# Counting by runs of 100 tiles, long table rows, early gathers, and a new order of the steps in a graph kernel

## The diff under test

It changes the prologue and the order of stages in two passes.

- The count deals the 400 tile slots to four groups of partitions by runs of 100 (slot = 100 u + t) and not by four neighbours and a separate fifth. The base table in DRAM has 25 long rows; four stores write it, where eight did.
- Block 0 and block 1 are gathered ahead of the branch, from index columns that ScalarE now copies. The destination work of VectorE stands ahead of the one-hot arrays, and these are built as one `lo_hots` and then four pieces of `hi_hots`.
- The branch value is formed before the base copies of VectorE, not after them.
- First pass: `mark_last` is first in ScalarE's step.
- Second pass: TensorE does `window_gather` before `project` and `turn_h` before `look_up`; ScalarE does `root` before `turned_to_sbuf`; VectorE begins with `pick_base` (of the step's block, not of the next), `invert_root` and `shifts` (a step later than before), and ends with `residual` and the statistics.

The diff, cut to its core:

```diff
     assert -(-N // HALF) <= LO * HI and G - 1 == P // LO
-    QUADS = (NB + 3) // 4
-    GROUPS = NB + 1 + QUADS
+    GROUPS = G * (NB // 4 + 1)
+    assert G * (NB + 1) <= 4 * GROUPS
     SLOTS = 4 * GROUPS
...
         n = (1 if short(i, s) else G) * LO
-        return base_dram.rearrange("(b h g) l -> b h (g l)", h=LO, g=G)[2 * i + s, 0:HI, 0:n]
+        return base_dram.rearrange("h (b w) -> b h w", w=G * LO)[2 * i + s, :, 0:n]
 
     col = lambda a: a.rearrange("(n o) -> n o", o=1)
...
     rows_dram = nc.dram_tensor("rows_dram", [3, NB + 1, BLK], fp16, kind="Internal").ap()
-    base_dram = nc.dram_tensor("base_dram", [4 * QUADS * LO * G, LO], fp16, kind="Internal").ap()
+    base_dram = nc.dram_tensor("base_dram", [HI, SLOTS * LO], fp16, kind="Internal").ap()
     h_dram = nc.dram_tensor("h_dram", [N, D], fp32, kind="Internal").ap()
     plan_dram = nc.dram_tensor("plan_dram", [NB + 1, ENTRY], i32, kind="Internal").ap()
...
-        STORES = 8
+        STORES = 4
...
         ROUNDS = -(-GROUPS // 8)
-        HALVES = 4 * 8 * (ROUNDS // 2)
+        PIECE = GROUPS // 4
+        assert PIECE * 4 == GROUPS
         CHUNKS = -(-LO // LOS)
...
         def _(pool):
             nc.gpsimd.memset(ident[:, :], 1.0).then_inc(s_const, 1)
+            nc.gpsimd.iota(number_i[:, :], pattern=[[P, G]], base=0, channel_multiplier=1).then_inc(s_iota, 1)
+            pool.wait_ge(s_const, 1)
+            nc.gpsimd.affine_select(out=ident[:, :], in_=ident[:, :], compare_op=ALU.is_equal, fill=0.0,
+                                    base=0, pattern=[[-1, P]], channel_multiplier=1).then_inc(s_ident, 1)
+            nc.gpsimd.iota(count_i, pattern=[[1, WIDE * P]], base=0, channel_multiplier=0).then_inc(s_iota, 1)
+            pool.wait_ge(s_float, 1)
             nc.gpsimd.memset(after[:, :], 1.0).then_inc(s_const, 1)
             nc.gpsimd.memset(before10[:, :], 10.0).then_inc(s_const, 1)
-            nc.gpsimd.iota(number_i[:, :], pattern=[[P, G]], base=0, channel_multiplier=1).then_inc(s_iota, 1)
-            nc.gpsimd.iota(count_i, pattern=[[1, WIDE * P]], base=0, channel_multiplier=0).then_inc(s_iota, 1)
             pool.wait_ge(s_const, 3)
-            nc.gpsimd.affine_select(out=ident[:, :], in_=ident[:, :], compare_op=ALU.is_equal, fill=0.0,
-                                    base=0, pattern=[[-1, P]], channel_multiplier=1).then_inc(s_const, 1)
...
-            def gather(e, rows_of, to, i, s):
+            def gather(e, rows_of, to, i, s, first=False):
+                if to is F.got and isinstance(i, int) and 2 * i + s < 2 and not first:
+                    return
                 tiles, rows = size(i, s)
                 if to is F.got:
                     pool.wait_ge(s_get, 2 * i + s + 1)
...
-                    ).then_inc(e.got_in[s], 16)
+                    ).then_inc(s_got[s] if to is F.got else e.got_in[s], 16)
...
+            for s in range(2):
+                gather(e0, x, F.got, 0, s, True)
             pool.wait_ge(s_span, 1)
             fits = pool.value_load(span_all[0:1, 0:1], min_val=0, max_val=NT)
             with pool.If(fits < WIDE):
...
                 for k in range(2):
                     act.wait_ge(s_bases[k], (CHUNKS + 1 - k) // 2)
-                to_first = base_dram[0:(NB + 1) * LO * G, :].rearrange("(b h g) l -> g h b l", h=LO, g=G)
-                to_fifth = base_dram.rearrange("(q u h g) l -> u g h q l", u=4, h=LO, g=G)
-                for g in range(4):
-                    act.dma_start(to_first[g, 0:HI, :, :], bases16[LO * g:LO * g + HI, 0:(NB + 1) * LO]
-                                  .rearrange("h (b l) -> h b l", l=LO)).then_inc(s_table, 16)
                 for u in range(4):
-                    act.dma_start(to_fifth[u, G - 1, 0:HI, :, :], bases16[LO * u:LO * u + HI, (NB + 1) * LO:CELLS]
-                                  .rearrange("h (q l) -> h q l", l=LO)).then_inc(s_table, 16)
+                    act.dma_start(base_dram[:, u * CELLS:(u + 1) * CELLS],
+                                  bases16[LO * u:LO * u + HI, :]).then_inc(s_table, 16)
...
+            nc.scalar.copy(warm[:, :], zeros[:, 0:1])
+            for k, to in enumerate((src_col, w_col, local_col)):
+                act.wait_ge(s_turned, k + 1)
+                nc.scalar.copy(to[:, :].rearrange("p (b g) -> p g b", g=G),
+                               wide[k % 2][:, 0:G * P].rearrange("p (g b) -> p g b", g=G)[:, :, 0:NB + 1]
+                               ).then_inc(s_cols, 1)
             for u in range(ROUNDS):
                 for k in range(2):
                     take_counts(u, k)
@@ -920,12 +934,11 @@
             with act.If(fits < WIDE):
                 act.wait_ge(s_local, 48)
                 store_bases()
-                steps(act, (3, lambda *b: attr_to_sbuf(F, *b)), (1, lambda *b: messages0(F, *b)), (0, mark_last), (3, clear_sorted),
+                steps(act, (0, mark_last), (3, lambda *b: attr_to_sbuf(F, *b)), (1, lambda *b: messages0(F, *b)), (3, clear_sorted),
                       (5, clear_nodes))
                 steps(act, (AHEAD - 1, lambda *b: normalize(n0, own(*b), own(*b), *b)),
                       (0, messages1), (AHEAD + 1, hidden_to_sbuf),
-                      (AHEAD + 2, turned_to_sbuf),
-                      (AHEAD, lambda *b: root(n0, *b)))
+                      (AHEAD, lambda *b: root(n0, *b)), (AHEAD + 2, turned_to_sbuf))
...
+            def get_rows(i, s, first=False):
+
+                if isinstance(i, int) and 2 * i + s < 2 and not first:
+                    return
+                tiles, rows = size(i, s)
+                if had(i, s, 2):
+                    dve.wait_ge(s_got[s], 16 * G * i)
+                nc.vector.tensor_copy(get_col[0:rows, s, 0:tiles],
+                                      edge_cols(src_col, i, s)[0:rows, :]).then_inc(s_get, 1)
 
             dve.wait_ge(s_src, 32)
             nc.vector.tensor_copy(tile_f[0:NB + 1, BLK:2 * BLK], tile_src[0:NB + 1, :]).then_inc(s_float, 1)
...
-            nc.vector.tensor_copy(lo_slots[:, 4 * (NB + 1):SLOTS - 2], by_slot(src_i)[:, 0:NB, 4]).then_inc(s_ints, 1)
-            nc.vector.memset(lo_slots[:, SLOTS - 2:SLOTS], float(LO)).then_inc(s_ints, 1)
-            dve.wait_ge(s_iota, 2)
-            nc.vector.tensor_copy(count_lo[:, :], count_i[:, 0:LO]).then_inc(s_number, 1)
-            dve.wait_ge(s_ints, 15)
-            dve.wait_ge(s_number, 1)
-            for a, z in ((0, HALVES), (HALVES, SLOTS)):
-                nc.vector.tensor_tensor(hi_hots[:, LO * a:LO * z].rearrange("p (t h) -> p t h", h=LO),
-                                        hi_slots[:, a:z].unsqueeze(2).to_broadcast([P, z - a, LO]),
-                                        count_lo[:, :].unsqueeze(1).to_broadcast([P, z - a, LO]), ALU.is_equal)
-                for k in range(LO):
-                    ins = nc.vector.tensor_scalar(lo_hots[:, k * SLOTS + a:k * SLOTS + z], lo_slots[:, a:z], float(k), None,
-                                                  ALU.is_equal)
-                ins.then_inc(s_hots, 1)
             dve.wait_ge(s_dst, 32)
...
-            nc.vector.tensor_copy(row_16[2][0:NB + 1, :], row_rank[0:NB + 1, :]).then_inc(s_row16, 1)
-
+
+            dve.wait_ge(s_cols, 1)
+            nc.vector.tensor_copy(src_i, src_col[:, :]).then_inc(s_ints, 1)
+            nc.vector.tensor_copy(count_lo[:, :], count_i[:, 0:LO]).then_inc(s_number, 1)
+            nc.vector.tensor_scalar(no_edge[:, :], number_i[:, 0:1], float(TAIL), float(LO * HI), ALU.is_ge,
+                                    ALU.mult).then_inc(s_number, 1)
+            nc.vector.memset(hi_slots[:, NT:SLOTS], float(LO * HI)).then_inc(s_ints, 1)
+            nc.vector.memset(lo_slots[:, NT:SLOTS], float(LO)).then_inc(s_ints, 1)
+            dve.wait_ge(s_ints, 3)
+            nc.vector.tensor_scalar(rank_i, src_i, 6, None, ALU.arith_shift_right).then_inc(s_ints, 1)
+            nc.vector.tensor_scalar(part_i, src_i, 11, None, ALU.arith_shift_right).then_inc(s_ints, 1)
+            dve.wait_ge(s_ints, 5)
+            nc.vector.tensor_scalar(src_i, rank_i, LO - 1, None, ALU.bitwise_and).then_inc(s_ints, 1)
+            nc.vector.tensor_copy(hi_slots[:, 0:NT], part_i[:, 0:NT]).then_inc(s_ints, 1)
+            dve.wait_ge(s_ints, 7)
+            dve.wait_ge(s_number, 2)
+            nc.vector.tensor_tensor(hi_slots[:, NT - 1:NT], hi_slots[:, NT - 1:NT], no_edge[:, :], ALU.add).then_inc(s_ints, 1)
+            nc.vector.tensor_copy(lo_slots[:, 0:NT], src_i[:, 0:NT]).then_inc(s_ints, 1)
+            dve.wait_ge(s_ints, 9)
+            get_rows(0, 0, True)
+            get_rows(0, 1, True)
+            for k in range(LO):
+                nc.vector.tensor_scalar(lo_hots[:, k * SLOTS:(k + 1) * SLOTS], lo_slots[:, :], float(k), None, ALU.is_equal)
+            for a in range(0, GROUPS, PIECE):
+                nc.vector.tensor_tensor(
+                    hi_hots[:, P * a:P * (a + PIECE)].rearrange("p (t u h) -> p t u h", u=4, h=LO),
```

(127 more changed lines are left out.)

30 lines of the change are left out of this document (removed).

## The computation

```python
# N = 50000, D = 96; edge_index = stack([src, dst])
ea = edge_attr @ W_edge.T + b_edge
msg = relu(x[src] + ea)
aggr = segment_sum(msg, dst, N)
h = relu(((1 + eps) * x + aggr) @ W1.T + b1)
x = layernorm(x + h @ W2.T + b2)              # layer 0
out = segment_sum(edge_weight * x[dst], src, N)   # layer 1 goes the other way
x = layernorm(x + out)
```

## Where the time went without the edit

| | before |
|---|---|
| median of 3 runs | 1514.96 us (1508.14 to 1524.65) |
| the profiled execution | 1516.58 us |
| its span in the trace | 1514.7 us |
| mean granted TensorE clock | 0.812 |
| TensorE busy | 1168.1 us (77%) |
| VectorE busy | 1141.5 us (75%) |
| ScalarE busy | 803.0 us (53%) |
| GpSimd busy | 793.0 us (52%) |
| TensorE busy in 150 to 300 us, 909 to 1000 us, 1240 to 1515 us | 124.5, 81.3, 151.7 us |
| GpSimd instructions in 150 to 450 us, 909 to 1180 us | 228, 185 |

### One profiled run, no edit

One profiled execution on the slowest core, in us unless ns is written; L12 is line 12 of the kernel. 1 busy time (PEld: TensorE's weight loads), 2 busy tenths in 40 slices (PEclk: granted clock), 3 DMA queues, 4 the chain that ended last, 5 costly groups with the idle time before them and its releaser, 6 DMA issues.

```text
span 1514.7 us, 40418 instructions
## 1 busy us (share of the span) xinstructions
PE 1168.1 (77%) x8582; PEld 1017.2 (67%) x8583; DVE 1141.5 (75%) x4674; ACT 803.0 (53%) x1914; POOL 793.0 (52%) x797
## 2 busy tenths in 40 slices
PE   0638887988798788888988989899999974666654
PEld 0318787888787777767777877777777773555543
DVE  8617787888778788867677677777777746999996
ACT  0314454445444444356666566666666623777776
POOL 1027777777767666407777677776666761000000
PEclk9968788687879999969999789999999985555555
DMA  0056666666656565334444344444444316888885
GB/s 19 17 85 172 171 165 163 167 169 171 154 153 154 149 161 152 101 114 130 126 131 140 103 139 127 133 135 129 126 124 124 108 52 171 225 218 220 223 221 140
DMA packets 258029, 215.09 MB, mean 142 GB/s; under 512 B 186424, under 2 KB 236403, under 8 KB 257981
## 3 DMA queue, kind: packets, MB, share of 16 engines
q1 hardware_dynamic: 152793, 121.68, 31.0%
q10 hardware_dynamic: 80164, 54.17, 12.4%
q0 software_dynamic: 25024, 38.65, 10.7%
HBM read 121.34 MB, written 73.87 MB: 129 GB/s over the span
## 4 chain that ended last, share of the span: by engine, by line
PE 39%; DVE 20%; issue 16%; ACT 10%; DMA 6%; DVEq 4%; ACTq 3%; POOL 2%; SPq 1%; POOLq 0%
PE mid L1482 13%; PE tot_ps L1459 7%; PE tot_ps L1555 5%; DMA sorted_dram<-work,put_col 4%; PE mid L1436 4%; PE wide L1459 4%; DVE stats L1291 4%; DVE nodes L1372 3%; ACT attr_t L839 2%; ACT work L808 2%; DVE work L1193 2%; PE wide L1425 2%; DVE mv L1301 2%; ACT work L822 2%; ACT work L819 2%
## 5 line engine op out<-in xcount | busy, mean ns | idle before, releaser
L736 POOL DMA_INDIRECT sorted_dram<-work,put_col x391 | 405.4, 1037 | 222.3 <-issue 167.1
L709 POOL DMA_INDIRECT work<-in_x,get_col x391 | 381.2, 975 | 206.0 <-issue 109.1
L1482 PE MATMUL mid<-nodes,work 128*128 x1918 | 262.0, 300 | 27.2 <-issue 19.5
L1482 PEld LDWEIGHTS mid<-nodes,work 128*128 128x128 f32 x1918 | 249.1, 213 | 38.8 <-issue 38.6
L1459 PE MATMUL tot_ps<-work 128*128 128x96 f32 x1154 | 194.9, 315 | 85.5 <-ACT work L822 80.0
L1459 PEld LDWEIGHTS tot_ps<-work 128*128 128x128 f32 x1154 | 171.6, 224 | 100.1 <-DVE nodes L1178 90.5
L1523 PE MATMUL mid<-work 112*64 112x96 f32 x1564 | 146.2, 373 | 106.7 <-DVE work L1364 106.7
L856 ACT ACTIVATE nodes<-nodes,shift,rstd (+1 forms) x391 | 148.6, 455 | 130.2 <-DVE shift L1316 130.2
L1523 PEld LDWEIGHTS mid<-work 112*64 112x64 f32 x1564 | 123.3, 225 | 129.6 <-DVE work L1364 68.1
L856 ACT ACTIVATE work<-nodes,shift,rstd 128x96 f32 (+1 forms) x391 | 148.7, 455 | 34.7 <-issue 34.1
L1159 DVE TENSOR_SCALAR work<-count_up,local_col 128x512 f32<-128x512 f32 x313 | 154.7, 495 | 0.0
(11 more groups left out here) (145 smaller groups left out, 1671.7 us busy)
## 6 DMA issues: line engine op xcount, KB each, us to landing
sorted_dram<-zeros ACTq DMA_DIRECT2D x79, 424.4 KB
work<-sorted_dram SPq DMA_DIRECT2D x78, 424.4 KB, 3.8
work<-rows_dram SPq DMA_DIRECT2D x156, 160.0 KB
work<-in_edge_attr SPq DMA_DIRECT2D x78, 240.0 KB
work<-in_x SPq DMA_DIRECT2D x78, 240.0 KB
nodes<-work SPq DMA_DIRECT2D x78, 240.0 KB
out_h<-work ACTq DMA_DIRECT2D x78, 240.0 KB, 4.3
work<-in_x,get_col POOLq DMA_INDIRECT x391
```

The source lines that it names most:

```text
L709: nc.gpsimd.indirect_dma_start(to[0:rows, s, g * D:(g + 1) * D], None, rows_of, bass.IndirectOffsetOnAxis(ap=get_col[0:rows, s, g:g + 1], ...
L736: nc.gpsimd.indirect_dma_start(sorted_dram, bass.IndirectOffsetOnAxis(ap=put_col[0:rows, s, g:g + 1], axis=0), F.msg1[0:rows, s, g * WORDS ...
L1482: ins = nc.tensor.matmul(mid[s][0:rows, g * D:(g + 1) * D], F.hot1[:, s, at:at + rows], nodes[:, bass.ds(first[g] * D + j * D, D)], start= ...
```

## Forecast, written ahead of the run

Each stage was taken to have its own limit, so gains were summed stage by stage: 27 (start) + 18 (first pass) + 27 (second pass) = 72 us off 1515, so 1443 us, range 1412 to 1478.

## On the chip

New time over old: 0.944, so faster.

The kernel after takes 1431.86 us (median of 4 runs, 1425.71 to 1442.66) against 1519.47 us for the kernel before in the runs beside it: a ratio of 0.944 (95% interval 0.936 to 0.952), 87.6 us less. The profiled executions span 1424.0 and 1514.7 us.

The account below looks back on a forecast made before the run.

Parts of the forecast that it names:

- The start: Prologue: about 20 us from four table stores for eight, 5 from earlier counting products, 2 from base copies; 27 us together.
- The caution about early gathers: Prologue: early gathers alone save little, since the third block still waits for the first sums; no size given.
- The first pass: TensorE's 80.0 us wait for ScalarE's last mark eases, then GpSimd limits at about 1.27 us a gather; 18 us back.
- The second pass: Window products ahead of the projection remove its 31.3 us wait for ScalarE's hidden copy; GpSimd stays just under TensorE; 27 us.
- What the forecast named second: Second pass: VectorE no longer stops for a store's landing before it forms the shift; no size of its own.
- The third pass: Last pass: unchanged, 0 us.
- The other side: Second pass: a loop through VectorE grows 1.3 us in each of 79 steps, 100 us, giving 1543 us; slower got 0.02.

## Looking back

### Why the prediction was right, and where its steps were wrong

The forecast was 1443 us (1412 to 1478), 72 us off; measured were 1431.86 us, 87.6 us off. The total held in part by luck: the first pass's term was too large and the second pass's much too small.

**Main cause.** The new order of the second pass gave most of it: alone, on the kernel before, it took 56.4 us off (1464.59 against 1521.03 us, ratio 0.961, 0.953 to 0.970). The start, alone, took 31.5 us off (1489.51 us, ratio 0.981, 0.972 to 0.990). Together 87.9 us, within the noise all that the whole change gave.

**A caution on these times.** One and the same kernel's time follows the mean granted TensorE clock of the execution: the kernel before took 1505.76 us at 0.823 and 1533.67 us at 0.795. By a line through its 27 executions (an estimate, 8.4 us for 0.01 of clock) the whole change is worth 82 to 92 us at like clock, the second-pass order 46 to 50, and the start 25 to 32.

**The start: 27 us forecast, 31.5 measured. The term held, its parts less well.** The forecast gave 20 us to the longer rows of the table stores, which take the 4.81 us issues off ScalarE. Between the branch value and the first clearing store there were 24.8 us before and 6.9 after, 18 us less, and the four long stores took 2.49 us. It gave 7 us to counting products and base copies in their new places; the branch value came 15.3 us earlier (66.64 against 81.89 us), since the products not only began 6.0 us earlier but ended 8.9 us earlier, and the work between them and the branch value shrank from 15.8 to 9.5 us. The caution about early gathers held: after the first two blocks GpSimd stood idle for 32.24 us until VectorE had the third block's column ready.

**The first pass: 18 us forecast, about 8 in the traces; wrong.** The step said that with ScalarE's last mark first, the 80.0 us that TensorE waits for it go, and GpSimd's 1.27 us a gather is the next limit. By its own figures (1.34 us a gather then, 1.27 to come) that would be 0.07 us for each of 391 gathers, 27 us and not 18. TensorE's wait did not go: it is now 89.5 us for VectorE's addition to the windows. That releaser could be seen before, as TensorE's weight loads for the same products waited 90.5 us for it. The gathers did not reach their limit either: the 381 behind the first two blocks took 515.2 us before and 507.4 after (the first starts at 113.50 and 80.31 us, the last at 628.7 and 587.7), 1.36 and 1.33 us each. Kernels whose first pass is that of before differ by 7 us in such a stretch, so how much the mark's new place gave is not settled. Nor is what sets the pass now: in 490 us of it TensorE was busy for 403 us and VectorE for 401.

**The second pass: 27 us forecast, 56.4 measured; the term was mis-sized and its reason half wrong.** It was sized by the 31.3 us that TensorE's projection waited for ScalarE's copy of the hidden layer. That wait did go (to 1.7 us of idle), but TensorE's and ScalarE's new order alone, which removes it, made the kernel 231 us slower (1752.26 us): the window products waited for VectorE's marks (the 0/1 matrices that they multiply by), these stood behind the residual (VectorE's addition of the projection to the nodes), and the residual waited for the projection, which now stood behind the products. Only with VectorE's new order does it pay, and then 18 us more (1464.59 against 1483.03 us; some 25 at like clock). In the 28 late steps with wide windows (about 54 matmuls a step), at the full clock in all these traces, VectorE's order alone left 209.7 us of 211.2, and the whole order 194.4.

What the forecast named second and gave no size, VectorE that no longer stops for a store's landing ahead of the shift, is about the other half: VectorE's new order alone took 38.0 us off (1483.03 us, ratio 0.974), of which 22 to 23 stand at like clock and the rest goes with a higher clock (0.823 to 0.835). Before, VectorE stopped for 88.9 us in 53 places for a row store of the step before to land, with the shift behind it that ScalarE's normalization needs. ScalarE waited 127.5 us for shifts in the second pass, and 45.1 after; but it now waits 86.3 us for the variance (1.9 before), so that its waits by themselves don't price the gain.

The decisive part is the move of the pick of base ranks and of the aim of the rows, in which the stop stands: the same new order without it, pick and aim still done for the next block at the end of the step, gave nothing (ratio 1.005), with 46.1 us of landing waits and 147.6 us of waits for shifts left. The move has three sides. The aim uses the store of two steps ago. It stands late in the step, where that store has landed (10.5 us of waits after; 68.7 us with the aim right behind the shift). And the pick stands first but for one short stage, since picking the own block late in the step made the kernel 41 us slower (1555.26 us, about 20 of it at like clock), with the look-up and ScalarE's root now waited for. How the gain divides over these is not settled: with the pick and the shift ahead and the stop kept behind them 24.4 us were measured (ratio 0.984, 0.974 to 0.994; 6 to 18 us at like clock), but in an execution whose trace doesn't show them.

The landing itself: no trace here has the time from a row store's issue to its landing, only the waits for it, 3.9 us at the longest in the kernel before. The Trainium skill, page "DMA: Bandwidth & Descriptors", section "Anatomy of one DMA — SWDGE (gpsimd) path", gives about 2.0 us of fixed cost for a transfer that GpSimd issues and puts most of it down to the receipt of the write at the target; no run here shows that figure. The same page, in "Rules for kernel authors", advises to issue early and "wait on its semaphore late", which is what the later aim does.

**The third pass: no change forecast, 1.2 us in the traces; right.**

**The other side.** The warning was a loop through VectorE that grows by 1.3 us a step, for 1543 us. Such a loop did exist, though not through the aim, and it was dearer: it is what the half change of TensorE and ScalarE alone ran into (231 us slower, at granted clocks of 0.701 to 0.734). Marks made early and the residual late break it: on that half change they brought the time to 1566.49 us, and pick and aim in their new places to 1464.59 us.

### What to carry to other kernels

When stages are reordered on several engines that run in lockstep, draw the ring of waits for all lists together: here TensorE's and ScalarE's better order cost 231 us by itself and gained 18 on top of VectorE's. A wait for a transfer's landing is priced by what stands behind it in the same engine's program order, not by its own microseconds; use the buffer of two steps ago, put the wait late, and don't let what frees another engine's PSUM come late for it. A wait's releaser in the profile is the one that came last: before counting its total as a gain, ask who comes next, as VectorE did behind ScalarE in the first pass.

### What was not expected of the hardware

The time of one and the same kernel follows the granted TensorE clock of the execution: on one chip the kernel before took 1505.76 us at a mean clock of 0.823 and 1530.21 us at 0.797. The order of the stages moved the clock too. The kernel whose window products stood in the ring ran at means of 0.701 to 0.734, where the kernel before had 0.795 to 0.820 on the same chip. Over a late window of 14 steps of the second pass it had 0.52, close to the lower of the two levels (1.2 GHz), though TensorE was busy there for 166.98 of 187.53 us; the kernel before had 1.00 with 96.23 of 105.06 us, nearly the same share. So a wait that is added or removed can move the clock as well. Stretches at the full clock in both kernels, as the 28 wide steps here, or windows at like clock, are the ones to compare: the 42 narrow steps shrank by 29 us with VectorE's order alone, and only some 4 us of each 14 steps were left at like clock.
